# Score fills in three single PSUM banks, masks on VectorE, and element-wise work of the recurrent layers moved between engines

**Profile.** The page is one execution under the profiler, slowest core; times in us unless marked ns, Lnnn a source line. Parts: engine busy times, 40 slices in busy tenths (PEclk is TensorE's granted clock), DMA queues, the critical chain, the costliest instruction groups (busy, mean ns, idle before and its releaser), DMA issues. The chain is left out here.

```text
span 1806.4 us, 33378 instructions
## 1 busy us (share of the span) xinstructions
PE 1547.0 (86%) x11138; PEld 960.0 (53%) x11138; DVE 1384.0 (77%) x3030; ACT 844.0 (47%) x1527; POOL 920.2 (51%) x1250
## 2 busy tenths in 40 slices
PE   0559489999999999999998587999998887999997
PEld 0558234444444444444443344878887445887886
DVE  7970467777777777777763577999998778999997
ACT  7442145565555555665554454433332443333332
POOL 1540223333333333333322377888886567888885
PEclk9999689999999999999998798999999888999999
DMA  2011311111111111111110300000001000000001
GB/s 98 0 24 24 100 39 46 48 48 41 42 39 43 47 47 47 47 46 38 36 43 7 119 24 19 1 0 0 0 0 30 18 1 1 1 0 0 0 6 42
DMA packets 87186, 54.88 MB, mean 30 GB/s; under 512 B 26433, under 2 KB 85313, under 8 KB 86721
## 3 DMA queue, kind: packets, MB, share of 16 engines
q1 hardware_dynamic: 87104, 53.87, 10.8%
HBM read 18.70 MB, written 9.44 MB: 16 GB/s over the span
## 5 line engine op out<-in xcount | busy, mean ns | idle before, releaser
L596 DVE TENSOR_REDUCE mx<-fill_ps 128x2 f32<-128x1024 f32 (+3 forms) x384 | 395.2, 1043 | 108.3 <-PE fill_ps L742 74.3
L486 ACT ACTIVATE p_sb<-tile_ps 128x1024 f32<-128x1024 f32 x320 | 327.3, 1023 | 209.4 <-PE tile_ps L765 209.4
L435 POOL TENSOR_SCALAR_AFFINE_SELECT p_sb<-p_sb 128x256 f32<-128x256 f32 (+1 forms) x448 | 190.8, 442 | 448.8 <-ACT p_sb L486 448.4
L780 PE MATMUL o_ps<-p_sb,v_aug 128*32 128x512 f32 (+3 forms) x2048 | 193.9, 452 | 0.7 <-POOL p_sb L435 0.6
L1792 PE MATMUL z_ps<-fold,dft 128*128 128x128 f32 x1536 | 186.8, 278 | 5.9 <-DVE fold L1699 3.5
L1792 PEld LDWEIGHTS z_ps<-fold,dft 128*128 128x128 f32 x1536 | 176.8, 192 | 15.2 <-DVE fold L1699 12.9
L1753 PE MATMUL z_ps<-ew,xmT 128*128 128x512 f32 x256 | 150.7, 673 | 28.6 <-DVE odd L1613 17.4
L1802 PE MATMUL w_ps<-wout,yg 128*128 (+1 forms) x512 | 150.0, 393 | 11.1 <-ACT yg L1519 8.7
L1816 PE MATMUL y_ps<-idft,yc 128*128 128x128 f32 x768 | 124.6, 286 | 35.7 <-DVE yc L1676 27.5
L735 PE MATMUL fill_ps<-ks,qs 62*128 62x512 bf16 (+3 forms) x1024 | 135.4, 302 | 8.4 <-DMA ks<-parts 6.2
L765 PE MATMUL tile_ps<-qs,ks 64*128 64x512 bf16 (+3 forms) x1024 | 126.0, 304 | 12.9 <-ACT p_sb L486 12.8
(11 more groups left out here) (192 smaller groups left out, 3197.0 us busy)
## 6 DMA issues: line engine op xcount, KB each, us to landing
qs<-parts SPq DMA_DIRECT2D x96, 128.0 KB, 2.4
ks<-parts SPq DMA_DIRECT2D x96, 128.0 KB, 2.4
x_sb<-in_x SPq DMA_DIRECT2D x16, 256.0 KB, 2.8
x_scratch<-x SPq DMA_DIRECT2D x16, 256.0 KB, 2.3
kdft<-in_kdft SPq DMA_DIRECT2D x1, 2304.0 KB, 8.5
qs<-mrow SPq DMA_DIRECT2D x128, 4.0 KB
xin<-x_scratch SPq DMA_DIRECT2D x16, 128.0 KB, 2.1
xin<-x_scratch SPq DMA_DIRECT2D x32, 64.0 KB, 2.1
```

The lines of the kernel that those rows point to most:

```text
L435: last = nc.gpsimd.affine_select(out=blk, in_=blk, compare_op=ALU.is_ge, fill=0.0, base=0, pattern=[[0, 4 if i == 4 else 2], [way, P]], ch ...
L486: nc.scalar.activation(p_sb[:, k % 2, i], tile_ps[:, :, :], ACT.Exp).then_inc(exped, 1)
L596: nc.vector.tensor_reduce(dst, src, AX.X, ALU.max).then_inc(reduced, 1)
L780: last = mm(o_ps[32 * j:32 * j + 32, i * P:S], v_aug[:, ppar, i, pk * HG + j, :], p_sb[:, pk % 2, t, b, col:col + S - i * P], start=i == 0 ...
```

**Timings so far.**

| what | value |
|---|---|
| median of 3 runs | 1806.86 us (1803.38 to 1810.33) |
| profiled execution, its own time | 1808.22 us |
| span of the profile | 1806.4 us |
| PE / PEld busy | 1547.0 us (86%) / 960.0 us (53%) |
| DVE busy | 1384.0 us (77%) |
| ACT / POOL busy | 844.0 us (47%) / 920.2 us (51%) |

**Task.**

```python
xn = _layernorm(x)
x = x + attention(xn, W_qkv, W_o) + ffn(xn, W1, b1, W2, b2)
xn = _layernorm(x)
x = x + s4d(xn, ...) + experts(xn, ...)

def attention(x, W_qkv, W_o):                 # 16 heads of 8 channels
    scores = einsum('bhqd,bhkd->bhqk', q, k) * hd ** -0.5
    scores = scores - slopes * rel
    scores = where(pos[None, :] > pos[:, None], finfo.min, scores)
    weights = softmax(scores, axis=-1)
    return einsum('bhqk,bhkd->bhqd', weights, v).reshape(b, s, d) @ W_o.T

def s4d(x, ...):                              # NL = 4 layers
    h = transpose(x, (0, 2, 1))
    for i in range(NL):
        z = layernorm_channels(h, ln_w[i], ln_b[i])
        y = irfft(rfft(z, n=2*L) * rfft(K_i, n=2*L), n=2*L)[..., :L] + z * D_skip[i]
        out = einsum('oh,bhl->bol', W_out[i], gelu(y)) + b_out[i]
        h = out[:, :H] * sigmoid(out[:, H:]) + h
    return transpose(h, (0, 2, 1))

def experts(x, ...):                          # 8 experts, the best one scaled by its probability
    probs = softmax(x @ router_w + router_b)
    return max(probs) * out_all[argmax(probs)]
```

**Change tried.** In attention: the fills go to three PSUM banks of one bank each, two banks to a fill, turning; the mask matmul goes, and DVE's reduction becomes one `tensor_tensor_reduce` per head, which adds the mask and takes the maximum (its sum is written back to the fill's bank). The freed bank makes a second one for the other results. In the recurrent layers: `fold2` goes from DVE to POOL, `yT` from POOL to DVE with a copy on ACT, the negated mean and the variance plus epsilon from DVE to ACT, and the gated product, the symmetric sums and one of the four spectral products are kept in PSUM instead of SBUF.

```diff
-        fill_ps = [pb(f"fill_ps{i}", [P, 2, S]) for i in range(2)]
+        fill_ps = [pb(f"fill_ps{i}", [P, S]) for i in range(FILL_BANKS)]      # FILL_BANKS = 3
-        misc_ps = pb("misc_ps", [P, S])
+        misc_ps = [pb(f"misc_ps{i}", [P, S]) for i in range(2)]
+        def misc_bank(kind, i, g=None):
+            return misc_ps[MISC.index(misc_key(kind, i, g)) % 2]
+        def fill_bank(idx, b):
+            return fill_ps[(2 * idx + b) % FILL_BANKS]
...
 # attention, DVE
-                                if len(pairs) == 2:
-                                    src = fill_ps[idx % 2][:, :, :].rearrange("p b (a k) -> p (b a) k", a=2)[:, :, 0:width]
-                                    dst = mx[:, g % 2, :, qb]
-                                else:
-                                    src = fill_ps[idx % 2][:, :, 0:width]
-                                    dst = mx[:, g % 2, pairs[0]:HG:2, qb]
-                                nc.vector.tensor_reduce(dst, src, AX.X, ALU.max).then_inc(reduced, 1)
+                                width, stride = fill_width(qb), fill_stride(qb)
+                                dve.nop(nofuse=True)
+                                for b in range(2):
+                                    for a, pr in enumerate(pairs):
+                                        src = fill_bank(idx, b)[:, a * stride:a * stride + width]
+                                        last = nc.vector.tensor_tensor_reduce(
+                                            src, src, mask_bf[:, qb % 2, S - width:S], 1.0, LOWEST, ALU.add, ALU.max,
+                                            mx[:, g % 2, 2 * b + pr, qb:qb + 1])
+                                    last.then_inc(reduced, 1)
 # attention, PE
-                    if back or idx >= 2:
-                        pe.wait_ge(reduced, at(n, G * FILLS, idx - 1))
+                    if back or idx >= 1:
+                        pe.wait_ge(reduced, at(n, 2 * G * FILLS, 2 * idx - 1))
...
-                            mm(out[:, b, a * stride:a * stride + width], qs[...], ks[...], start=a == 0, stop=False)
-                    for b in range(2):
-                        if len(pairs) == 2:
-                            o = out[:, b].rearrange("p (a k) -> p a k", a=2)[:, :, width - P:width]
-                            last = mm(o, ident_bf[:, :], mask_bf[:, qb % 2], start=False, stop=True)
-                        else:
-                            last = mm(out[:, b, width - P:width], ident_bf[:, :], mask_bf[:, qb % 2, 0], start=False, stop=True)
+                            last = mm(fill_bank(idx, b)[:, a * stride:a * stride + width], qs[...], ks[...], start=True, stop=True)
...
+                def use(self, kind, i, n, g, xpar):
+                    m, k = misc_index(kind, i, n, g)
+                    bank = MISC.index(misc_key(kind, i, g)) % 2
+                    self.wait_taken(self.was[bank])
+                    self.misc(kind, i, m, k, xpar, g)
+                    self.was[bank] = (kind, m, k)
...
 # recurrent layers, POOL
+                    if live(k, -1):
+                        nc.gpsimd.tensor_tensor(fold2[:, cur, :, 0], fold1[:, :, 0], fold1[:, :, 1], ALU.add)
+                        nc.gpsimd.tensor_tensor(fold2[:, cur, :, 1], fold1[:, :, 0], fold1[:, :, 1], ALU.subtract).then_inc(fold2_done, 1)
                     if live(k, 2):
-                        nc.gpsimd.tensor_tensor(y4[:, 0:2], sym[:, :, 0], sym[:, :, 1], ALU.add)
-                        nc.gpsimd.tensor_tensor(y4[:, 2:4], sym[:, :, 0], sym[:, :, 1], ALU.subtract).then_inc(yT_done, 1)
 # recurrent layers, ACT
+                def negate(self, n, par, mv, neg, eps):
+                    act.wait_ge(mv, at(n, 1, 1))
+                    nc.scalar.activation(mneg[:, par], mv2[:, par, :, 0], ACT.Copy, scale=-1.0).then_inc(neg, 1)
+                    nc.scalar.activation(var2[:, par], mv2[:, par, :, 1], ACT.Identity, bias=eps_t[:, 0:1]).then_inc(eps, 1)
...
+                        nc.scalar.activation(r_sb[:, :, :], halves[:, :, 1], ACT.Copy).then_inc(r_done, 1)
 # recurrent layers, DVE
-                    dve.wait_ge(mv, at(n, 1, 1))
-                    nc.vector.tensor_scalar(mneg[:, par], mv2[:, par, :, 0], -1.0, None, ALU.mult)
-                    nc.vector.tensor_scalar(var2[:, par], mv2[:, par, :, 1], EPS, None, ALU.add).then_inc(eps, 1)
...
-                        nc.vector.scalar_tensor_tensor(gt[:, :, :], th[:, :, :], 1.0, w_ps[:, :, 0:D], ALU.add, ALU.mult).then_inc(g_done, 1)
+                        nc.vector.scalar_tensor_tensor(glu, th[:, :, :], 1.0, glu, ALU.add, ALU.mult).then_inc(g_done, 1)
...
-                        nc.vector.tensor_tensor(pr[:, 3], zs, bb, ALU.mult).then_inc(prod_c, 1)
+                        dve.wait_ge(prod_s, at(n, 1, 0))
+                        nc.vector.tensor_tensor(zs, zs, bb, ALU.mult).then_inc(prod_c, 1)
...
-                        nc.vector.tensor_tensor(sym[:, 0].rearrange("p a d -> p (a d)"), p_, q_sb[:, :], ALU.add)
-                        nc.vector.tensor_tensor(sym[:, 1].rearrange("p a d -> p (a d)"), p_, q_sb[:, :], ALU.subtract).then_inc(sym_done, 1)
+                        nc.vector.tensor_tensor(y[:, HALF:S], y[:, 0:HALF], q_sb[:, :], ALU.subtract)
+                        nc.vector.tensor_tensor(y[:, 0:HALF], y[:, 0:HALF], q_sb[:, :], ALU.add).then_inc(sym_done, 1)
...
+                        nc.vector.tensor_tensor(y4[:, 0:2], halves[:, :, 0], r_sb[:, :, :], ALU.add)
+                        nc.vector.tensor_tensor(y4[:, 2:4], halves[:, :, 0], r_sb[:, :, :], ALU.subtract).then_inc(yT_done, 1)
...
-                        nc.vector.tensor_tensor(fold2[:, cur, :, 0], fold1[:, :, 0], fold1[:, :, 1], ALU.add)
-                        nc.vector.tensor_tensor(fold2[:, cur, :, 1], fold1[:, :, 0], fold1[:, :, 1], ALU.subtract).then_inc(fold2_done, 1)
```

More of the change, by code:

```diff
@@ L44 @@
 STACKS = 2 * N_PROD
+LOWEST = -3.0e38
+FILL_BANKS = 3
 def bf16_parts(a):
@@ L62, in shape_constants @@
     c["ident"] = np.eye(P, dtype=np.float32)
-    c["ident_bf"] = np.eye(P, dtype=np.float32).astype(bf)
     i = np.arange(P)
-    c["mask_bf"] = np.repeat(np.stack([np.where(i[None, :] > i[:, None], BIG, 0.0),
-                                       np.where(i[None, :] < i[:, None], BIG, 0.0)], 1).astype(bf)[:, :, None], 2, 2)
+    mask = np.zeros((P, 2, S), np.float32)
+    mask[:, 0, S - P:] = np.where(i[None, :] > i[:, None], BIG, 0.0)
+    mask[:, 1, S - P:] = np.where(i[None, :] < i[:, None], BIG, 0.0)
+    c["mask_bf"] = mask.astype(bf)
     start = 2.0 ** (-2.0 ** (-(math.log2(H) - 3)))
@@ L211, in attention @@
         stored = sem("stored")
[L213 removed]
+        N_LOADS = 8
         LAST = NB - 1
@@ L294, in misc_index, with misc_key @@
             return n, i
+        def misc_key(kind, i, g):
+            return (kind, g if kind in ("mrow", "otr") else i)
+        MISC = [misc_key(kind, i, g) for g in range(G) for kind, i in unit_steps(g, True, True, True, True) if kind in TAKEN]
+        def misc_bank(kind, i, g=None):
+            return misc_ps[MISC.index(misc_key(kind, i, g)) % 2]
+        def fill_bank(idx, b):
+            return fill_ps[(2 * idx + b) % FILL_BANKS]
         def exp_unit(n, g):
@@ L455, in take_xT @@
                     act.wait_ge(xT_put, at(n, 1, 1))
-                    nc.scalar.activation(xnT[:, par], misc_ps[:, :], ACT.Copy).then_inc(xT_taken, 1)
+                    nc.scalar.activation(xnT[:, par], misc_bank("xT", 0)[:, :], ACT.Copy).then_inc(xT_taken, 1)
                 def high(self, n, which):
@@ L463, in high @@
                         act.wait_ge(stacked, at(n, 16 * STACKS, 0))
-                    nc.scalar.activation(parts[:, which, 0, :], misc_ps[:, :], ACT.Copy).then_inc(qk_high, 1)
+                    nc.scalar.activation(parts[:, which, 0, :], misc_bank("qk", which)[:, :], ACT.Copy).then_inc(qk_high, 1)
                 def mid(self, n, which):
@@ L501, in slot @@
                                     act.wait_ge(ffn2_put, at(n, 1, 0))
-                                nc.scalar.activation(hT[:, i, :], misc_ps[:, :], ACT.Relu,
+                                nc.scalar.activation(hT[:, i, :], misc_bank("ffn1", i)[:, :], ACT.Relu,
                                                      bias=b1[:, i:i + 1]).then_inc(ffn1_taken, 1)
@@ L505, in slot @@
                                 act.wait_ge(oT_put, at(n - 1, 1, 1))
-                                nc.scalar.activation(oT[:, :], misc_ps[:, :], ACT.Copy).then_inc(oT_taken, 1)
+                                nc.scalar.activation(oT[:, :], misc_bank("oT", 0)[:, :], ACT.Copy).then_inc(oT_taken, 1)
                 def after(self):
@@ L527, in before @@
                     dve.wait_ge(gamma_ps, 1)
-                    self.link(nc.vector.tensor_scalar(gsum[:, 2:4], misc_ps[:, 0:2], 1.0 / (D * FF), EPS, ALU.mult, ALU.add))
+                    self.link(nc.vector.tensor_scalar(gsum[:, 2:4], misc_bank("xT", 0)[:, 0:2], 1.0 / (D * FF), EPS, ALU.mult, ALU.add))
```

(49 more changed lines are left out.)

119 lines of the change are left out of this document (61 added, 58 removed).

**Forecast.** It took PE to bound attention and DVE, 97% busy, the recurrent layers, where PE would bound after the change. 1807 - 25 (attention) - 45 (recurrent layers) - 5 (experts) = 1732 us, range 1670 to 1800.

**After the run.** Run time went up by 4.7%.

The change makes the kernel slower: 1893.03 us median (1886.39 to 1895.79, four runs) against 1808.53 us before, ratio 1.0467 with a 95% interval of 1.0431 to 1.0502. The profiled execution has a span of 1891.1 us.

A forecast was written before the change was run, and what follows sets the result against it.

The forecast's parts named there:

- PE bounds attention; without the mask matmuls it could fall to about 9.3 us a group: Attention: PE, 96% busy, bounds a group at about 11.2 us; deleting its mask matmuls could bring PE to about 9.3 us.
- the hoped-for 25 us: Attention: a group takes 11.2 us, 0.4 us less than before, over 64 groups: 25 us gained.
- VectorE goes to about 10 us a group: Attention: narrower reductions that also read the mask add 1.5 to 2 us a group, taking DVE from 8.3 to about 10.
- The way named as the strongest to a slower kernel: Attention: accumulating pass 0.2 us dearer, DVE some 13 us a group, shallow banks add no overlap; 1850 us; slower given 0.09.
- With three half-fill banks PE and VectorE will wait for each other, yet a group takes 11.2 us, 0.4 less: Attention: a fill begins once half of the one before is reduced; nearly equal engines wait, yet a group takes 11.2 us.
- The second shared bank helps little: Attention: a second shared bank for the other results helps little, as PE hardly idles; no size given.
- The recurrent layers gain 45 us in 64 turns, and the experts 5: Recurrent layers: PE then bounds, turn 9.8 to 9.1 us, 64 turns, 45 us; expert blocks' statistics shrink on DVE, about 5 us.

**Why the prediction was wrong.**

The prediction was 1732 us, a gain of 75; measured were 1893 us, a loss of 85. The direction was wrong, and the time lies outside the range of 1670 to 1800.

The main cause of the measured outcome is the cut from four fill banks (PSUM banks that hold the scores until VectorE has taken their maxima) to three. With four fill banks and one shared bank, and all else of the change kept, the kernel took 1782 us, the same as with the whole attention of before and only the recurrent layers changed (1783 us). With three fill banks it took 1858 us with the new masking pass and 1849 us with the old reduction, each with one shared bank. So the missing fill bank costs 76 or 66 us, and the second shared bank, which went with it, another 35 us on top (1858 to 1893 us).

Step by step:

- *PE bounds attention; without the mask matmuls it could fall to about 9.3 us a group.* The work did fall, from 481 to 428 us in the same 500 us when four banks were kept, but by 1.2 us a group and not 1.9, to 9.9 us. The two rows of mask matmuls hold 82.3 us, yet only 53 us went: the rows of matmuls overlap, and all those of the kernel before add up to 586 us for 481 us of busy time. And the time did not fall at all: attention stayed at 742 us against 739. A share of 96% busy had been read as the bound; what TensorE (PE) saved turned into waits for VectorE, 51.1 us instead of 32.8 at the transpose of the maxima and 23.3 us instead of 2.1 at the fills. What holds a group at 11.6 us then, with TensorE busy 86% and VectorE 83%, was not tried. By this step the hoped-for 25 us would not have come even with four banks.
- *VectorE goes to about 10 us a group.* Right: 9.6 us with four banks, 10.0 us in the change. The masking pass over 512 elements has 715 ns, and its accumulator read of 142 ns overlaps the next pass, so passes start 0.61 to 0.65 us apart. The dearer pass changed nothing at four banks (1782 against 1783 us). The way named as the strongest to a slower kernel, an accumulating pass so dear that VectorE becomes the bound at 13 us a group, did not happen: VectorE was busy 72% of attention, as before. The other half of that same way, that the shallow fill banks add no overlap, is what happened.
- *With three half-fill banks PE and VectorE will wait for each other, yet a group takes 11.2 us, 0.4 less.* This is the step that failed. That they would wait was seen, but the wait was given no price; a group took 13.7 us, and the fourth bank alone was worth 66 to 76 us. The last two fills of a group have pieces of all four heads each, with little other work for PE between them, and the next group's first fill may not start until VectorE has gone through one of them and half of the other, with the layer norm in between at times. In the trace of the changed kernel TensorE stands idle there for 1.91 us in a group with the layer norm and for 1.14 us in one without; with four banks the same fill goes out before VectorE has begun on the last one. Handing over each half of a fill by itself won back 6 us by the medians (1887 us), which is not clear of noise, but it also made the fills' matmuls dearer (109.2 us instead of 85.2 in 500 us), so it does not settle how much the way of handing over counts beside the number of banks.
- *The second shared bank helps little.* It costs 35 us. With it the granted clock in attention is 0.88, without it 0.97. TensorE's idle time is the same with and without it, 2.3 and 2.4 us a group; its busy time is 11.4 against 10.4 us, so the loss is in slower matmuls. Why this bank brings the clock down stays open.
- *The clock was left out of the sum.* Before, TensorE kept its full 2.4 GHz from 300 to 800 us. After, at the ends of some groups it has waits such as those of 0.5 and 1.9 us in the trace, and then runs for some 6 us at 1.2 GHz, where eight value matmuls take 1.93 us instead of 1.07. The Trainium skill, "TensorE: Matmul & The Clock Gate", section "A second HAM failure mode: psum-queue depth-cycling", tells of a kernel whose TensorE idles briefly between groups of matmuls while cycling PSUM banks, and whose clock gate swings between half and full rate; by that rule, the trace agrees, with 0.88 in the changed kernel against 1.00 before. As a test, giving TensorE about 1.9 us more work a group (each score tile's matmuls twice) brought the clock back to 0.98 and made the kernel 16 us faster, 1877 us. The three banks did not need the clock to do harm, though: with the old reduction they cost 66 us at a clock of 1.00.
- *The recurrent layers gain 45 us in 64 turns, and the experts 5.* The mechanism was right: VectorE fell from 100% to 83% busy, TensorE rose from 93% to 99% and is the new bound. The size was not: with the attention of before kept and only the recurrent layers changed, the kernel took 1783 instead of 1805 us, 22 us less. The turn had been taken as 9.8 us, for which the prediction shows no row; a steady turn was 8.61 us and became 7.98 us, 0.63 us less against the 0.7 forecast. Each turn has one subtraction, `yc`, that can be counted. From its first to its last start in each of the two passes, 31 turns each, the trace of the change shows 266.7 and 263.2 us before and 251.9 and 248.7 us after, 29.3 us less, so a turn gained 0.47 us on the mean and not 0.63. The experts gave about 1 us instead of 5: from attention's last exponential to the first `yc` it is 142.5 us before and 141.5 us after, and between the two passes 132.7 and 132.4 us.

**What to carry to other kernels.**

Count buffers between two engines by the longest run of work that the consumer has queued between two hand-overs, not by the mean load: here two engines at 72 and 84% busy stood in each other's way, and one bank was worth 66 to 76 us, against 22 us from the work that was moved in the recurrent layers. That the longest run is the right measure is argued from one place in the trace; no run varied it. When TensorE's work shrinks or its waits grow, look at its granted clock in the same window, since a saving can be paid back at half rate. Take the length of a pipeline's period from the starts of one instruction in a stretch that holds nothing else.

**What the runs showed of the hardware.**

- The mean busy share of TensorE did not tell its clock. Over the 500 us from 300 to 800 us it was busy 428 us at a granted clock of 1.00 (four fill banks, new pass), 415 us at 0.88 (the change), 434 us at 0.87 (finer hand-over) and 407 us at 0.97 (one shared bank). The mean alone does not decide it.
- The two additions on VectorE with both inputs in SBUF took 839 and 1220 ns for 256 elements, against 408 ns with an input in PSUM, and a 4-element scaling in the same turn took 570 ns. On POOL (GpSimd) the same two additions took 732 and 727 ns, and there was no such slow VectorE row left in a turn. The Trainium skill, "VectorE: DVE Perf Modes", section "Two Vector instructions with no wait between them", says that VectorE's second SBUF read interface is shared with GpSimd. The trace of before agrees: the second addition took 0.41 us when it began at 1151.45 us, with POOL idle, as did the five others of the 32 in the first pass that found POOL idle; the one at 1159.42 us began 0.03 us after an addition of 1.28 us on POOL, took 1.52 us and ended 0.27 us behind it. A subtraction of 512 elements with both inputs in SBUF took only 674 ns; the one at 1157.26 us began with POOL idle, 0.16 us before POOL's next instruction. So two inputs in SBUF were slow here beside a running instruction of POOL, and not by themselves.
